# A graph layer with a BitNet feed-forward: who issues the transposes, and where the ternary steps and the W1 load stand

**Profiler page.** One profiled execution on the slowest core, in us unless ns is written; L12 is line 12 of the kernel. 1 busy time (PEld: TensorE's weight loads), 2 busy tenths in 40 slices (PEclk: granted clock), 3 DMA queues, 4 the chain that ended last, 5 costly groups with the idle time before them and its releaser, 6 DMA issues.

```text
span 1448.0 us, 18764 instructions
## 1 busy us (share of the span) xinstructions
PE 1317.8 (91%) x6370; PEld 621.5 (43%) x6370; DVE 868.7 (60%) x1531; ACT 664.8 (46%) x905; POOL 12.8 (1%) x27
## 2 busy tenths in 40 slices
PE   9999999899999986779999852898999969999999
PEld 5444445455444432334444320343444424444444
DVE  7745442435777765659734642554676658777784
ACT  8666563444123323314414542554772136665460
POOL 0000000000000000000000000000000000000000
PEclk9999999999999998889999985899999989999999
DMA  8597995732244633318856798789667743744414
GB/s 320 186 294 250 300 262 206 265 121 102 109 167 175 206 92 111 116 62 274 289 208 170 166 193 174 218 238 334 223 209 289 193 108 80 240 102 116 112 34 117
DMA packets 202517, 269.10 MB, mean 186 GB/s; under 512 B 110400, under 2 KB 143936, under 8 KB 199360
## 3 DMA queue, kind: packets, MB, share of 16 engines
q1 hardware_dynamic: 145184, 248.85, 52.5%
q10 hardware_dynamic: 55808, 13.90, 6.4%
q0 software_dynamic: 1440, 5.24, 2.0%
HBM read 184.33 MB, written 57.67 MB: 167 GB/s over the span
## 4 chain that ended last, share of the span: by engine, by line
PE 70%; DVE 10%; ACT 7%; DMA 5%; ACTq 5%; issue 2%; SPq 0%; DVEq 0%; POOL 0%
PE ps L2158 33%; PE ps L2479 8%; PE ps L2581 8%; PE ps L2544 8%; PE ps L2289 5%; PE ps L2358 3%; ACTq L1035 2%; PE ps L2438 2%; ACTq L1051 2%; DMA x_scratch<-TMP 1%; DMA Zb<-blocks_scratch 1%; PE ps L2297 1%; ACT Zb L964 1%; ACT STREAM L964 1%; PE ps L2210 1%
## 5 line engine op out<-in xcount | busy, mean ns | idle before, releaser
L2158 PE MATMUL ps<-S,XH 128*128 128x512 f16 x1440 | 325.7, 386 | 0.0
L2158 PEld LDWEIGHTS ps<-S,XH 128*128 128x128 f16 x1440 | 143.1, 100 | 171.4 <-issue 12.1
L930 ACT ACTIVATE AT<-ps 128x320 f16<-128x320 f32 x40 | 17.5, 438 | 201.4 <-PE ps L2158 201.4
L2158 PE MATMUL ps<-S,Zb 128*128 128x512 f16 x480 | 106.4, 379 | 0.0
L2289 PE MATMUL ps<-XH,S 128*128 128x512 f16 (+1 forms) x576 | 103.9, 342 | 0.0
L2158 PE MATMUL ps<-Zb,XH 128*128 128x512 f16 x432 | 94.8, 379 | 0.0
L2438 PE MATMUL ps<-Zb,AT 128*128 128x512 f16 x400 | 88.9, 384 | 6.1 <-DVE TMP L1732 6.1
L1554 DVE TENSOR_SCALAR STREAM<-tables,keys 128x320 f16 x240 | 71.5, 298 | 25.4 <-issue 12.5
L2438 PE MATMUL ps<-XH,AT 128*128 128x512 f16 x400 | 86.7, 379 | 0.0
L2479 PE MATMUL ps<-Zb,S 128*128 128x512 f16 x240 | 59.8, 402 | 26.4 <-ACT Zb L1015 20.1
L2358 PE MATMUL ps<-STREAM 128*128 x240 | 42.7, 316 | 38.3 <-DVE STREAM L1556 38.3
(11 more groups left out here) (310 smaller groups left out, 1988.2 us busy)
## 6 DMA issues: line engine op xcount, KB each, us to landing
STREAM<-in_w_all SPq DMA_DIRECT2D x48, 512.0 KB, 5.2
STREAM<-in_w1t SPq DMA_DIRECT2D x46, 512.0 KB, 5.2
STREAM<-in_w2t SPq DMA_DIRECT2D x36, 512.0 KB, 4.8
XIN<-in_x SPq DMA_DIRECT2D x20, 512.0 KB, 5.2
SPLIT<-in_w2t SPq DMA_DIRECT2D x16, 512.0 KB, 4.5
w2q_scratch<-STREAM SPq DMA_DIRECT2D x16, 512.0 KB, 4.6
blocks_scratch<-S SPq DMA_DIRECT2D x4, 1792.0 KB, 8.5
blocks_scratch<-STREAM SPq DMA_DIRECT2D x4, 1792.0 KB, 8.7
```

Source lines behind the costliest of these rows:

```text
L2158: last = mm(acc[:, n * BANK:(n + 1) * BANK], left(l, kc), right(kc, r)[:, n * BANK:(n + 1) * BANK], start=(kc == 0 and i == 0), stop=(kc = ...
```

**Old kernel.**

- time, median of 3 runs: 1452.34 us (1444.46 to 1452.72)
- profiled execution, its own time: 1449.84 us
- its span: 1448.0 us
- TensorE (PE) busy: 1317.8 us, 91%
- VectorE (DVE) busy: 868.7 us, 60%
- ScalarE (ACT) busy: 664.8 us, 46%

**Computes.**

```python
xn = layernorm(x)
h  = relu(xn @ Ws0 + mean_over_edges(xn) @ Wn0 + b0)      # first graph layer
g  = h @ Ws1 + mean_over_edges(h) @ Wn1 + b1              # second graph layer
q, k, v = relu(xn @ Wq + bq), relu(xn @ Wk + bk), xn @ Wv + bv     # 16 heads
m  = ((q @ k.T) / (L * 64)) @ v @ Wo + bo                 # linear attention, by head
x1 = x + g + m
x2 = layernorm(x1)
# bitlinear: rows rounded to -128..127 by their maximum, weights to -1, 0, 1 by their mean |w|
out = x1 + bitlinear(gelu(bitlinear(x2, w1)), w2)
```

**Patch.** The transposes of h, and those of the first eight tiles of x2, are issued by SP and no longer by ScalarE. In the s0 stage and beside the h rows, VectorE's part of a quad, its store and the next load come one tile after ScalarE's rounding. Nine quads stand in the s0 stage, from its first tile on, four beside the h rows, and 19 in place of 22 among the `st` products. The mean of |w1| is taken earlier on VectorE. In the x1 stage VectorE makes the next tile's x1 rows while ScalarE rounds this tile's x2; the rounding of tile 7 moves into the first `f1` step. W1 comes in seven loads, spread over the x1 rows, in place of three at the start of that stage. The diff, cut:

```diff
 BLOCKS = ("B11", "B21", "B22", "T1", "T2", "T3", "T4")
 SLOT_OF = (dict(B11=5, B21=6, T2=7, T3=0, T1=1, B22=2, T4=3), dict(B11=8, B21=5, T2=6, T3=7, T1=0, B22=1, T4=2))
 LOAD_ORDER = ("B11", "B21", "T2", "T3", "T1", "B22", "T4")
-EARLY_QUADS = 6
-EDGE_QUADS = 10
+EARLY_QUADS = 9
+EDGE_QUADS = 13
 SUMS_AT = {1: (0, 1), 2: (2, 3), 3: (4,), 5: (5,), 6: (6,), 7: (7,)}
 DEG_AT = 7 * BANK
 M_BANK = {0: 6, 1: 6, 2: 6, 3: 6, 4: 0, 5: 6, 6: 2, 7: 4}
...
         NPW_all = NPW[:, :, :].rearrange("p w k -> p (w k)")
         W1_QUADS = 4 * KC // 2
-        S0_QUADS = {t: t - 3 for t in range(3, 9)}
+        S0_QUADS = {t: t for t in range(EARLY_QUADS)}
         H_QUADS = {t: EARLY_QUADS + t // 2 for t in range(1, NT - 2, 2)}
-        ST_QUADS = ((10, 11), (12, 13), (14, 15), (16, 17), (18, 19), (20, 21), (22, 23, 24), (25, 26), (27, 28, 29), (30, 31))
+        ST_QUADS = [range(max(EDGE_QUADS, EDGE_QUADS + 2 * i - 1), EDGE_QUADS + 2 * i + 1) for i in range(2 * PAIRS)]
         N_QUADS = W1_QUADS + HC // 2
         F1_BANKS = ((4, 5, 6), (7, 0, 1))
...
             quad_load(1)
             late_mean(NT + 1)
             for t in range(NT):
-                if t in S0_QUADS:
-                    i = S0_QUADS[t]
-                    quad_store(i)
-                    if i + 2 < EARLY_QUADS:
-                        quad_load(i + 2)
                 if t + 2 < KC:
                     load_split(Wneigh0, t + 2, t % 2, 34 + t)
                 sp.wait_ge(S("s0"), t + 1)
                 sp.dma_start(rows(s0_d, t), u_out[:, t % 2, :]).then_inc(S(f"rows_out{t % 2}"), 16)
+                if t - 1 in S0_QUADS:
+                    i = S0_QUADS[t - 1]
+                    quad_store(i)
+                    if i + 2 < EARLY_QUADS:
+                        quad_load(i + 2)
             def prep_load(n):
...
                 block_load(0, name)
-            for t in range(NT):
-                if t + 2 < NT:
-                    sp.wait_ge(S("h_t1"), t + 1)
-                    s0_load(t + 2)
-                if t in H_QUADS:
-                    i = H_QUADS[t]
-                    if i + 1 < EDGE_QUADS + 1:
+            def h_turn_left(p):
+                sp.wait_ge(S("h_lo"), 4 * p + 1)
+                for l in range(2):
+                    nc.sync.dma_start_transpose(XH[:, l, :, tile_of(2 * p)], HL[:, 0, l, :])\
+                        .then_inc(S("h_turned0"), 16)
+            def h_turn_rest(p):
+                sp.wait_ge(S("h_lo"), 4 * p + 4)
+                for l in range(2):
+                    nc.sync.dma_start_transpose(XH[:, l, :, tile_of(2 * p + 1)], HL[:, 1, l, :])\
+                        .then_inc(S("h_turned1"), 16)
+                for l in range(2):
+                    nc.sync.dma_start_transpose(h_more[:, l, :, tile_of(p)], more_rows[:, l, :])\
+                        .then_inc(S("h_turned1"), 16)
+            for p in range(PAIRS):
+                for t in (2 * p, 2 * p + 1):
+                    if t + 2 < NT:
+                        sp.wait_ge(S("h_t1"), t + 1)
+                        s0_load(t + 2)
+                    if t - 1 in H_QUADS:
+                        i = H_QUADS[t - 1]
                         quad_load(i + 1)
-                    quad_store(i)
+                        quad_store(i)
+                    if t == 2 * p:
+                        h_turn_left(p)
+                    elif p < PAIRS - 1:
+                        h_turn_rest(p)
             sp.wait_ge(S("g0_ps"), NT)
             for name in LOAD_ORDER[3:]:
                 block_load(0, name)
+            h_turn_rest(PAIRS - 1)
+            block_load(1, "B11")
             quad_load(EDGE_QUADS + 1)
-            sp.wait_ge(S("h_lo"), 4 * PAIRS)
-            block_load(1, "B11")
-            def st_quads(i):
-                for n in ST_QUADS[i]:
+            def st_quads(i, which=slice(None)):
+                for n in ST_QUADS[i][which]:
                     quad_load(n + 2)
                     quad_store(n)
...
             for name, product in zip(LOAD_ORDER[1:], ("P1", "P2", "P6", "P7", "P5", "P3")):
                 sp.wait_ge(S("st_ps"), st_done(PAIRS - 1, product))
                 block_load(1, name)
-                if product == "P6":
-                    st_quads(PAIRS - 1)
+                if product in ("P6", "P3"):
+                    st_quads(PAIRS - 1, slice(0, 1) if product == "P6" else slice(1, None))
             for i in range(PAIRS, 2 * PAIRS - 1):
                 st_quads(i)
...
             sp.wait_ge(S("st_ps"), 14 * PAIRS)
             for b in range(2):
                 sp.wait_ge(S(f"made_out{b}"), 16 * N_QUADS // 2)
-            sp.dma_start(S1[:, :], w1q_d[:, 8 * D:24 * D]).then_inc(S("w1q_in"), 16)
-            sp.dma_start(split_f8.bitcast(F16), w1q_d[:, 0:4 * D]).then_inc(S("w1q_in"), 16)
-            sp.dma_start(stream16, w1q_d[:, 24 * D:32 * D]).then_inc(S("w1q_in"), 16)
-            sp.dma_start(w2_in_S0, w2q_d[:, 12 * D:16 * D]).then_inc(S("B22_in"), 16)
+            def w1_load(n):
+                part = (0, 2, 5, 6, 4, 3, 7)[n]
+                to = split_f8.bitcast(F16) if part == 0 else S1[:, 4 * D * (part - 2):4 * D * (part - 1)] if part < 6 else \
+                    stream16[:, 4 * D * (part - 6):4 * D * (part - 5)]
+                sp.dma_start(to, w1q_d[:, 4 * D * part:4 * D * (part + 1)]).then_inc(S("w1q_in"), 16)
+            w1_load(0)
+            w1_load(1)
             def x1_moves(t):
                 sp.wait_ge(S("x1"), t + 1)
...
                     x1_load_u(t + 2)
                 sp.dma_start(rows(x1_d, t), TMP[:, t % 2, :]).then_inc(S(f"out{t % 2}"), 16)
+            def x2T_turn(t, j):
+                sp.wait_ge(S("r"), t + 1)
+                nc.sync.dma_start_transpose(x2T[:, :, tile_of(t)], r_rows[:, j, :]).then_inc(S(f"turned{j}"), 16)
             for t in range(NT - 2):
                 x1_moves(t)
+                if t + 2 < 7:
+                    w1_load(t + 2)
+                if t == 5:
+                    sp.dma_start(w2_in_S0, w2q_d[:, 12 * D:16 * D]).then_inc(S("B22_in"), 16)
+                x2T_turn(t, t % 2)
             def hid_turn(t, half, product):
...
                 wait(sp, "sums", 4 * p - (1 if product == 1 else 0) if p else 0)
                 nc.sync.dma_start_transpose(hid_A[2 * (t % 2) + half], hid_q[:, half * 2 * D:(half + 1) * 2 * D])\
                     .then_inc(S(f"gT{half}"), 16)
-            def x2T_turn(t, j):
-                sp.wait_ge(S("r"), t + 1)
-                nc.sync.dma_start_transpose(x2T[:, :, tile_of(t)], r_rows[:, j, :]).then_inc(S(f"turned{j}"), 16)
             def w2_load(name, part):
                 sp.dma_start(W2[name].rearrange("p k n -> p (k n)").bitcast(F16),
...
                 A(to[:, 3:7, 0, :], sum_blocks, ACT.Copy, scale=scale).then_inc(S("prep_hi"), 1)
             act.wait_ge(S("s0_ps"), NT)
-            for b in range(2):
-                act.wait_ge(S(f"made_out{b}"), 16 * EARLY_QUADS // 2)
             for t in range(NT):
                 if t < KC:
                     prep_act(t)
+                if t == 0:
+                    for b in range(2):
+                        act.wait_ge(S(f"made_out{b}"), 16 * ((EARLY_QUADS + 1 - b) // 2))
                 z_act("z0", t, 4 * (t % 2), Z0_SCALE)
...
                         wait(act, "h_turned1", 64 * p)
                         A(HL[:, 1, 0, BANK:D], TMP[:, 1, BANK:D], ACT.Copy).then_inc(S("h_hi"), 1)
                     A(banks(4), TMP[:, j, :], ACT.Square, accum_out=at("h_sq", t)).then_inc(S("h_sq"), 1)
-                    if j == 0:
-                        act.wait_ge(S("h_lo"), 4 * p + 1)
-                        for l in range(2):
-                            nc.scalar.dma_start_transpose(XH[:, l, :, tile_of(t)], HL[:, 0, l, :])\
-                                .then_inc(S("h_turned0"), 16)
                 if p == PAIRS - 1:
                     act.wait_ge(S("c_x"), 1)
                     st_copy(0, 0)
                 act.wait_ge(S("h_sums"), 4 * p + 4)
                 A(HL[:, 1, 0, 0:BANK], sum_rows[:, 3 * BANK:4 * BANK], ACT.Copy).then_inc(S("h_hi"), 1)
                 A(more_rows[:, 0, :], sum_rows[:, 0:3 * BANK], ACT.Copy).then_inc(S("h_hi"), 1)
-            def h_turn(p):
-                act.wait_ge(S("h_lo"), 4 * p + 4)
-                for l in range(2):
-                    nc.scalar.dma_start_transpose(XH[:, l, :, tile_of(2 * p + 1)], HL[:, 1, l, :])\
-                        .then_inc(S("h_turned1"), 16)
-                for l in range(2):
-                    nc.scalar.dma_start_transpose(h_more[:, l, :, tile_of(p)], more_rows[:, l, :])\
-                        .then_inc(S("h_turned1"), 16)
             act.wait_ge(S("prep_out0"), 16 * KC // 2)
             act.wait_ge(S("w_scales"), 2)
...
                     if t in H_QUADS:
                         for part in range(4):
                             quad_round(H_QUADS[t], part)
-                h_turn(p)
             def z1_at(r, t, half):
...
```

(30 more changed lines are left out.)

**Outcome.** Run time went down by 6.1%.

The changed kernel takes 1358.86 us (median of 4 runs, 1358.47 to 1359.87) against 1448.4 us of the kernel before in the same comparison; the ratio is 0.9386, 95% interval 0.9343 to 0.9428. That is 89.5 us less.

A forecast was written before the change was run, and what follows sets the result against it. TensorE was taken to set the time, busy 1317.8 of 1448 us, so at most 130 us of idle time could be won, plus clock. Gains 30 + 45 + 4 + 12 = 91 us, less 10, gave 1371 us; 1340 to 1412 8 times in 10.

The forecast's parts named there:

- The forecast gave the stretch 30 us: First stretch: with VectorE one tile behind ScalarE's rounding and three more quads moved in, 30 us gain, clock included.
- The forecast was 45 us: Around the h rows: transposes issued by SP gain 35 us from gaps, 5 from edge sums before them, 5 from the clock.
- Fewer quads among the state products: State products: fewer ternary quads should free TensorE's wait of 6.3 us for blocks; counted as 4 us.
- Pieces of W1: x1 rows: W1 in pieces lets them out, removing TensorE's 11.9 us wait before the first hidden products; 12 us with clock.
- 10 us taken back for a busier SP queue: Whole kernel: 10 us deducted from the summed gains for new waits on the busier SP queue.
- the strongest way to a slower kernel: h rows: SP, blocked in transposes, sends rows, quads and blocks late; the stage loses 40 us more, kernel 1475 us.

**Why the prediction was right, and where its steps were not.**

The forecast was 1371 us and the time is 1358.9, well inside 1340 to 1412. The main cause was named rightly. It is two waits in which a queue in program order held up an engine that others needed: VectorE stood waiting for ScalarE's rounding while TensorE needed its one-hot tables, and ScalarE stood issuing DMA transposes while TensorE needed its copies. The sizes of the steps came out less well than the sum. In what follows the first stretch is the time up to the first edge sum, the middle one the edge sums, h rows and state products (`st`), the last one the x1 rows and the feed-forward; they gained 35.1, 41.9 and 13.6 us.

**The main cause, first part: VectorE's wait for ScalarE's rounding.** In the first stretch VectorE stood 44.5 us in six waits for ScalarE to round the quad of the same tile, and made the one-hot tables for TensorE only afterwards. One tile behind, it does not wait for it at all. With this wait put back alone, in nine tiles, the changed kernel took 1417.5 us in place of 1358.9. The forecast gave the stretch 30 us, as the balance of the wait and of three more quads. Measured: 35.1 us. 5.2 us of that are another wait, for the sum of |w1| on VectorE, gone from the changed kernel's trace; the change makes that sum earlier. The forecast left it out, though the diff shows it. Three other kernels with the early sum show 0.2, 1.6 and 2.0 us of this wait, so it varies, and it was not tried alone. What is left, 29.9 us, meets the 30 of the forecast. With six quads in the stretch as before, it gained 47.0 us (753.3 less 706.3): the three moved quads cost 11.8 there, 16.3 us of waits for pairs in place of 8.2 among it.

**The main cause, second part: ScalarE's queue held by the transposes of h.** With the transposes alone put back on ScalarE the changed kernel took 1398.1 us, 39.3 more. Moved to SP in the kernel before, together with SP's order beside the h rows, they brought it to 1419.9 us from 1445.6. That shows the cause. The size is another matter. The forecast was 45 us: 35 from the two gaps between the edge sums and the second step of the state products, 5 from the edge sums, 5 from the clock. In the change as a whole the gaps fell from 50.3 to 15.4 us, which is 34.9, and the edge sums' waits from 6.1 to 0; of the clock the middle stretch shows 2.7 us. But the meeting of 35 and 34.9 is partly luck, as the fewer quads had a share in those gaps. With the transposes on SP and the quads as before, in the kernel before, 25.0 us of gaps stayed and the middle stretch gained 32.3 us; undone in the changed kernel they cost it 35.0. So the transposes were worth 32 to 35 us of this stretch and not 45.

The Trainium skill, in "TensorE: Matmul & The Clock Gate", section "Architectural detail: the array is 16× 32×32, not 1× 128×128", says that ScalarE and VectorE work off their queues strictly in order; the trace agrees, with a relu that waited 14.9 us behind two transposes where they were put back on ScalarE. The same skill, in "DMA: Bandwidth & Descriptors", section "Issuing engines are not separate DMA queues", says that DMAs end up on the same 16 DMA engines whoever issues them, and that the issuing saves only the sequencer's time, "which is usually small relative to the DMA itself". The first half fits the transposes that held SP for up to 9.6 us, though no run here tests it. The second half does not hold beside the h rows: a transpose of the left rows took 2.1 us to issue against 6.4 to landing by the medians of the kernel before, and two in a row took 10.0 and 10.5 us to issue. That time was worth 39 us of the kernel, because ScalarE had other work waiting behind it.

**The clock.** In the kernel before, TensorE's mean granted clock was 0.65 from 850 to 900 us, in and behind the long gap, between its two levels of 1.2 and 2.4 GHz; at the h rows of the changed kernel (805 to 860 us) it is 0.88. A tile of the s0 stage began at a matmul of the counts of 1.25 us for four before and of about 0.8 now. Of the 90.6 us of span 12.5 are shorter busy time: 8.1 in the first stretch, 2.7 in the middle one, 1.6 in the last.

**Fewer quads among the state products: 4 us forecast, and the step is wrong.** It was to free TensorE's wait of 6.3 us for blocks. That wait is gone with 19 quads there and with 22, so their number did not decide it, and near its place TensorE now waits 12.0 us (11.9 with 22) for ScalarE's copy, which stands behind the rounding of a quad whose load took 17.7 us to land. What the fewer quads did is in the gap before the second step of the state products, 18.9 us with 22 and 8.5 with 19, and in two waits of 1.6 and 2.0 us: 14.2 us in the middle stretch. As three of them cost 11.8 us in the first stretch, the changed kernel took 1363.2 us with the old numbers, hardly to be told from 1358.9.

The middle stretch can thus be read in three steps: 345.4 us before, 313.1 with the transposes on SP, 317.7 with the rest of the change but 22 quads, 303.5 with 19. That is 32.3 gained, 4.6 lost and 14.2 gained, 41.9 in all, where the forecast had 45 and 4.

**Pieces of W1: 12 us forecast, 13.6 measured, and the cause was wrong.** I read 20.3 us of DMA in the chain as what the rows of x1 lost behind W1. That is the time from issue to landing; VectorE's wait for it was 5.2 us. With all of W1 loaded at once the changed kernel took 1358.4 us, so that in the new order the pieces give nothing. With the old order of rows and rounding, and pieces, it took 1366.4 us, and the last stretch 343.5 us: in the old order the pieces are worth 5.9 of the 13.6, and the new order, which makes the next tile's rows early and moves the rounding of tile 7, takes the rest and would take those as well. By the trace, tile 7's rounding left the path between the last edge sum and the first hidden products (a gap of 5.6 us in the old order with pieces, none in the new), and the slack of VectorE takes up the stall.

**10 us taken back for a busier SP queue.** In the edge sums and h rows they did not come: the edge sums run without a gap, and what SP's transposes delay there shows at most in the last pair, inside the 15.4 us. The 4.6 us above and the wait of 12.0 us, whose quad load is issued after SP was held 8.8 us by three block loads, may be such a cost of SP's new order; that was not tried.

The sum of the forecast before that deduction was 91 us, against 90.6 of the span and 89.5 of the time. That it meets so closely is luck: by stretches the forecast was 5 too little, 7 too much and 1.6 too little, and inside the middle one it had the transposes 10 to 13 us too high and the quads 10 too low. The time forecast for the strongest way to a slower kernel, 1475 us, does not follow from its terms: without the 45 us, with 40 lost in their place and the other 46 gained, it would be 1446.

Not tried alone were the early sum of |w1|, the transposes of x2 on SP, and the later stores of the quads.

**What to carry to other kernels.**

Ask of every DMA issue whose queue it stands in and what stands behind it: an issue took 10 us here, in a stretch in which the DMA engines were 0.96 busy, and it should be given to a queue whose next item nobody is waiting for. Where one engine feeds TensorE and also finishes another engine's side work, let the side work lag one step, so that its input is ready when it comes up; here it cost 58.6 us when put back, more than any other edit, and it moves no work to another engine. A long DMA in the chain of waits is a latency, not a loss: before splitting the transfer, look at how long the engine waited for it (5.2 of 20.3 us here), and whether that engine has slack behind it. And read a sum that comes out right step by step: two steps here were off by 10 us or more each, in opposite directions.

**What the runs showed of the hardware.**

The time to issue a DMA transpose is not a constant. The same instruction, a transpose of 128x1024 float16 values, held its queue for 1.25 us at the least and up to 10.5 us on ScalarE before, up to 12.9 us on ScalarE with the change otherwise in, and up to 9.6 us on SP. Those above 9 us stand just behind block loads of 1 MB that SP issued, in stretches with the DMA share at 0.93 to 0.96. It is not a matter of transposes alone: in the changed kernel a plain block load held SP for up to 7.5 us, against a median of 0.6 for the loads into the same tile. The median time to landing of the transposes of the left rows was 6.4 us when ScalarE issued them in the kernel before and 4.2 us when SP did in the changed one. Whether that is the queue or only the moment of issue was not tried apart.
